# Layer 0 attention: exponentials kept whole, values in four column tiles, row sums by additions

## What was changed

The exponentials are no longer split. Each tile goes as fp32 into four matmuls, one for each block of 128 query columns, each with the 32 latent key columns as weights, into its own 32 partitions of the bank. They are issued in bursts, after steps 3, 7, 10 and 12 of a pair. The ring of exponentials grows to eight buffers. Row sums no longer come out of these matmuls: GpSimd adds up ten of a pair's tiles (nine additions) and VectorE three (two additions), and eight small matmuls per pair against a column of ones finish the sums beside the outputs. ScalarE copies the gathered values in four pieces. The latent keys of the first batch are computed by quadrant, as those of later batches are, and are then put in place by copies on ScalarE and VectorE.

```diff
@@ -113,10 +113,10 @@
         k0 = kT_hl
         k_hl0 = [take("r", 512, at=wkv_at + (2 + i) * KT * HD) for i in range(2)]
-        v0 = v_hl
+        v0 = spare(v_at, 2, TT, LKV)
         q0 = [qT_hl[i // 2][:, (i % 2) * 2:(i % 2) * 2 + 2, :].rearrange("p h s -> p (h s)") for i in range(4)]
-        p_hi = [pT_hl[0][:, i, :] if i < 3 else uT_hl[0].rearrange("p h s -> p (h s)") for i in range(4)]
-        p_lo = [pT_hl[1][:, i, :] if i < 3 else uT_hl[1].rearrange("p h s -> p (h s)") for i in range(4)]
+        sum_pool, sum_dve = [[spare(pT_at + (2 * n + i) * 512, 512) for i in range(2)] for n in range(2)]
+        fold = spare(pT_at + 6 * 512, LKV)
         ctx_f = [spare(i * KT * NKP, KT, NKP) for i in range(2)]
         wqk_f = spare(wo_at, BLK0, GRP, P)
         wqk_hl = [take("r", BLK0, GRP, P, at=wq_at + i * BLK0 * GRP * P) for i in range(2)]
...
@@ -146,7 +146,7 @@
         xb = take("f", QT, D)
         xs = [xb] + [take("f", QT, D, at=mask_at + i * QT * D) for i in range(B - 1)]
         nat = take("f", QT, D)
-        p_f += [spare(xnT_at + KT * S + i * 512, 512) for i in range(2)]
+        p_f += [spare(a + i * 512, 512) for a in (xnT_at + KT * S, pT_at + 4 * 512) for i in range(2)]
         raw_at = top["f"]
         raw_w = take("f", 2, 1024)
         knat = take("f", 4, P)
...
@@ -307,9 +307,13 @@
         AHEAD0 = 4
-        RING0 = 6
-        WHOLE = (5, TT - 1)
+        RING0 = 8
+        VALUES_AT = (3, 7, 10, 12)
+        SUMS_BY_VECTOR = (5, 6, 12)
+        SUMS_BY_POOL = tuple(t for t in range(TT) if t not in SUMS_BY_VECTOR)
+        ADDS_POOL, ADDS_VECTOR = len(SUMS_BY_POOL) - 1, len(SUMS_BY_VECTOR) - 1
         MISC = 7
+        FIRST_KEYS = 4
         def quarters_until(s):
             return min(8 * ALL_PAIRS, 8 + min(s + 2, 8 + -(-8 * (s + 1) // TT)))
...
@@ -335,13 +339,18 @@
         def placed(at, s):
             return [p for p in at if at[p] == s]
-        def whole(k):
-            return k % TT in WHOLE
-
-        SPLIT_TILES = [k for k in range(STEPS0) if not whole(k)]
-
-        def split_before(k):
-            return k // TT * (TT - len(WHOLE)) + sum(1 for t in range(k % TT) if t not in WHOLE)
+        def adds_by_pool(k):
+
+            return k // TT * ADDS_POOL + max(sum(1 for t in SUMS_BY_POOL if t <= k % TT) - 1, 0)
+
+        def adds_by_vector(k):
+
+            return k // TT * ADDS_VECTOR + max(sum(1 for t in SUMS_BY_VECTOR if t <= k % TT) - 1, 0)
+
+        def adds_with(k):
+
+            tiles, adds = (SUMS_BY_VECTOR, adds_by_vector) if k % TT in SUMS_BY_VECTOR else (SUMS_BY_POOL, adds_by_pool)
+            return adds(k) + (k % TT == tiles[0])
         ROWS_IN = {t: 3 + t for t in range(EARLY)}
         ROWS_X = {t: 1 + t for t in range(EARLY)}
...
@@ -592,15 +601,15 @@
         def k0_products(b):
-            return 4 + b
+            return b + 1
         def k0_halves(b):
-            return 4 + 5 * (b - 1) + 1
+            return 5 * b + 1
         def k0_done(n):
-            return n + 1 if n < 4 else k0_halves(n // 4) + n % 4 + 1
+            return k0_halves(n // 4) + n % 4 + 1
         XNT0 = 2 * (B - 1)
...
@@ -666,8 +675,10 @@
                 load_wqk(k)
             for b in range(1, B):
                 sp.dma_start(xs[b], rows_of(x[b])).then_inc(dma_x[b], 16)
-            for dst, src in ((wvu_sb[:, :, 0:LKV], wvu.rearrange("p (h d) -> p h d", d=LKV)), (norm_w, norms)):
-                sp.dma_start(dst, src).then_inc(dma_const, 16)
+            for g in range(4):
+                sp.dma_start(wvu_sb[LKV * g:LKV * (g + 1), :, 0:LKV],
+                             wvu[0:LKV].rearrange("p (h d) -> p h d", d=LKV)).then_inc(dma_const, 16)
+            sp.dma_start(norm_w, norms).then_inc(dma_const, 16)
             load_ctx(1)
             sp.wait_ge(pool_fill, 1)
             rows_all = xs_d.rearrange("r q p c -> p (r q) c")
...
@@ -883,10 +894,16 @@
                 pool.wait_ge(pool_tmp, tmp_n)
                 return pool.tensor_tensor(dst, mid[:, 0:n], half_exp[:, 0:n], ALU.pow)
-            def low0(k):
-                i = split_before(k)
-                pool.wait_ge(act_h0, i + 1)
-                pool.tensor_tensor(p_lo[i % 4], p_f[k % RING0], raw(p_hi[i % 4]), ALU.subtract).then_inc(pool_l0, 1)
+            def sum0(k):
+                p, t = divmod(k, TT)
+                i = SUMS_BY_POOL.index(t)
+                pool.wait_ge(act_e, k + 1)
+                if i == 1 and p >= 2:
+                    pool.wait_ge(pe_y0, p - 1)
+                if i > 1:
+                    pool.wait_ge(pool_a0, adds_by_pool(k) - 1)
+                left = p_f[(k - t + SUMS_BY_POOL[0]) % RING0] if i == 1 else sum_pool[p % 2]
+                pool.tensor_tensor(sum_pool[p % 2], left, p_f[k % RING0], ALU.add).then_inc(pool_a0, 1)
             def wqk_low(k):
                 pool.wait_ge(act_wqk, k + 1)
...
@@ -928,12 +945,12 @@
             for k in range(BLK0):
                 wqk_low(k)
             for k in range(STEPS0):
-                if not whole(k):
-                    low0(k)
+                if k % TT in SUMS_BY_POOL[1:]:
+                    sum0(k)
                 for n in placed(ROOT_AT, k):
-                    pool.wait_ge(pool_l0, split_before(k + 1))
+                    pool.wait_ge(pool_a0, adds_by_pool(k))
                     root_of_variance(n)
-            pool.wait_ge(pool_l0, len(SPLIT_TILES))
+            pool.wait_ge(pool_a0, ADDS_POOL * ALL_PAIRS)
             bias(0)
             bias(1)
             root_of_variance(6)
...
@@ -1232,48 +1249,38 @@
                     pe.wait_ge(act_u0, p)
                 if t == 0 and p % PAIRS == 0:
                     pe.wait_ge(act_v0, 4 * (p // PAIRS) + 4)
-                keys = v0[p // PAIRS % 2][0:n, t, :]
-                if whole(k):
-                    pe.wait_ge(act_e, k + 1)
-                    pe.matmul(ps[:, Y, :], raw(keys), p_f[k % RING0][0:n], start=t == 0,
-                              stop=t == TT - 1).then_inc(pe_av0, 1)
-                else:
-                    i = split_before(k)
-                    pe.wait_ge(pool_l0, i + 1)
-                    pe.matmul(ps[:, Y, :], keys, p_hi[i % 4][0:n], start=t == 0, stop=False)
-                    pe.matmul(ps[:, Y, :], keys, p_lo[i % 4][0:n], start=False,
-                              stop=t == TT - 1).then_inc(pe_av0, 1)
+                pe.wait_ge(act_e, k + 1)
+                for g in range(4):
+                    ins = pe.matmul(ps[LKV * g:LKV * (g + 1), Y, 0:P], v0[0:n, p // PAIRS % 2, t, :],
+                                    p_f[k % RING0][0:n, g * P:(g + 1) * P], start=t == 0, stop=t == TT - 1)
+                ins.then_inc(pe_av0, 1)
             def outputs0(p):
                 misc_free(("Y", p))
                 pe.wait_ge(act_u0, p + 1)
                 if p == 0:
-                    pe.wait_ge(dma_const, 32)
+                    pe.wait_ge(dma_const, 80)
+                pe.wait_ge(pool_a0, ADDS_POOL * (p + 1))
+                pe.wait_ge(dve_a0, ADDS_VECTOR * (p + 1))
                 w = LKV + 1
                 for q in range(QT):
                     for j in range(2):
-                        e = 2 * q + j
-                        ins = pe.matmul(ps[:, MISC, e * w:(e + 1) * w], u0[:, j * S + q * P:j * S + (q + 1) * P],
-                                        wvu_sb[:, 2 * (p % PAIRS) + j, :], start=True, stop=True)
+                        e, g = 2 * q + j, 2 * j + q
+                        qs = slice(g * P, (g + 1) * P)
+                        pe.matmul(ps[:, MISC, e * w:e * w + LKV], u0[:, qs], wvu_sb[:, 2 * (p % PAIRS) + j, 0:LKV],
+                                  start=True, stop=True)
+                        pe.matmul(ps[:, MISC, e * w + LKV:(e + 1) * w], sum_pool[p % 2][:, qs], ones[:, 0:1],
+                                  start=True, stop=False)
+                        ins = pe.matmul(ps[:, MISC, e * w + LKV:(e + 1) * w], sum_dve[p % 2][:, qs], ones[:, 0:1],
+                                        start=False, stop=True)
                 ins.then_inc(pe_y0, 1)
-            def keys0(n, c, bank, ks):
-
-                b = n // 4
-                c0, w = CHUNKS0[c]
-                for k in ks:
-                    pe.wait_ge(dma_ctx[b % 2][k], 16 * (b // 2 + 1))
-                    ins = pe.matmul(ps[:, bank, 0:w], wdkv_sb[:, k, :], ctx_f[b % 2][:, k, c0:c0 + w],
-                                    start=k == 0, stop=k == KT - 1)
-                if ks[-1] == KT - 1:
-                    ins.then_inc(pe_k0, 1)
-
-            def keys_by_quadrant(b, k):
+            def keys_by_quadrant(b, k, bank):
                 pe.wait_ge(dma_ctx[b % 2][k], 16 * (b // 2 + 1))
                 for c, (c0, w) in enumerate(CHUNKS0):
-                    ins = pe.matmul(ps[LKV * c:LKV * (c + 1), MISC, 0:w], wdkv_sb[:, k, 0:LKV],
+                    ins = pe.matmul(ps[LKV * c:LKV * (c + 1), bank, 0:w], wdkv_sb[:, k, 0:LKV],
```

(92 more changed lines are left out.)

## The computation

```python
C_q = Q @ Wq_d                                   # Q: layer-normed x, (4, 256, 512); Wq_d: (512, 64)
C_kv = K @ Wkv_d                                 # K: ctx_4096, (4, 1601, 512); Wkv_d: (512, 32)
CqWqk = (C_q @ W_qk).reshape(b, n, H, LKV)       # H = 16, LKV = 32
scores = jnp.einsum('bnhl,bkl->bhnk', CqWqk, C_kv) / jnp.sqrt(LKV)
attn = jax.nn.softmax(scores, axis=-1)
V_up = (C_kv @ Wv_u).reshape(b, nkv, H, HD)
out = jnp.einsum('bhnk,bkhd->bnhd', attn, V_up)
```

## The kernel as it stood

| | |
|---|---|
| median of 3 runs | 3633.24 us (3632.39 to 3635.38) |
| profiled execution: time, span | 3630.95 us, 3629.2 us |
| busy over the whole span | TensorE 97%, VectorE 68%, ScalarE 59%, GpSimd 41% |
| busy in 300 to 400 us of the span | TensorE 97.35 us, VectorE 70.96, ScalarE 89.72, GpSimd 85.03 |
| granted TensorE clock in 300 to 400 us | 1.00 of full speed |
| chain that ended last, by engine | TensorE 92%, VectorE 3%, GpSimd 2% |

### One profiled run, no edit

One profiled execution on the slowest core, in us unless ns is written; L12 is line 12 of the kernel. 1 busy time (PEld: TensorE's weight loads), 2 busy tenths in 40 slices (PEclk: granted clock), 3 DMA queues, 4 the chain that ended last, 5 costly groups with the idle time before them and its releaser, 6 DMA issues.

```text
span 3629.2 us, 76980 instructions
## 1 busy us (share of the span) xinstructions
PE 3513.8 (97%) x24448; PEld 3199.0 (88%) x24448; DVE 2456.5 (68%) x5035; ACT 2153.1 (59%) x5208; POOL 1492.9 (41%) x1943
## 2 busy tenths in 40 slices
PE   7999998999999999999999999999999999989995
PEld 5677775899999999999999999999999999978995
DVE  5767774676777777667777776676777766766555
ACT  4889894455555565555556555555655555545773
POOL 4789897322223232222234222222422222265555
PEclk9999999999999999999999999999999999999998
DMA  9970000210011210110112001001210010127887
GB/s 359 364 250 1 37 1 18 83 35 29 29 30 44 79 42 29 35 29 29 37 52 77 29 29 35 29 29 42 90 35 29 29 35 29 53 90 245 284 278 253
DMA packets 99003, 302.01 MB, mean 83 GB/s; under 512 B 12064, under 2 KB 12064, under 8 KB 98080
## 3 DMA queue, kind: packets, MB, share of 16 engines
q1 hardware_dynamic: 93728, 283.29, 23.4%
q0 software_dynamic: 5120, 16.78, 1.4%
HBM read 233.97 MB, written 100.14 MB: 92 GB/s over the span
## 4 chain that ended last, share of the span: by engine, by line
PE 92%; DVE 3%; POOL 2%; issue 1%; ACT 1%; DMA 0%; POOLq 0%; DVEq 0%; ACTq 0%; SPq 0%
PE ps L1121 66%; PE ps L1481 10%; PE ps L1243 2%; PE ps L1203 2%; PE ps L1224 2%; PE ps L1244 2%; PE ps L1592 1%; PE ps L1238 1%; PE ps L1607 1%; DVE arena_f L2299 1%; PE ps L1390 1%; PE ps L1736 1%; PE ps L1257 1%; ACT arena_r L1794 1%; POOL arena_r L889 1%
## 5 line engine op out<-in xcount | busy, mean ns | idle before, releaser
L1121 PE MATMUL ps<-arena_r 128*128 128x256 f32 (+3 forms) x17364 | 2686.4, 308 | 7.7 <-DVE arena_r L2209 3.9
L1121 PEld LDWEIGHTS ps<-arena_r 128*128 128x128 f32 (+1 forms) x17364 | 2358.5, 188 | 148.2 <-issue 9.6
L2209 DVE TENSOR_TENSOR arena_r<-ps,arena_r 128x512 fp32r<-128x512 f32 (+4 forms) x1515 | 790.5, 530 | 504.3 <-ACT arena_r L1794 502.7
L1794 ACT ACTIVATE arena_r<-ps 128x512 fp32r<-128x512 f32 (+5 forms) x1591 | 725.2, 474 | 644.0 <-PE ps L1481 351.4
L2257 DVE CUSTOM_DVE_ANT_0 arena_f<-ps,arena_f 128x801 f32<-128x801 f32 (+1 forms) x512 | 523.0, 1022 | 134.6 <-PE ps L1121 110.2
L859 POOL CAST arena_r<-arena_f 128x512 fp32r<-128x512 f32 x194 | 119.8, 617 | 1046.6 <-PE ps L1121 885.0
L1481 PE MATMUL ps<-arena_f 128*128 128x128 f32 (+1 forms) x3328 | 502.3, 273 | 7.4 <-DVE arena_r L2209 5.6
L1942 ACT ACTIVATE arena_f<-arena_f 128x1601 f32<-128x1601 f32 x256 | 417.4, 1632 | 114.2 <-DVE arena_f L2261 113.6
L1794 ACT ACTIVATE arena_r<-arena_f 128x512 fp32r<-128x512 f32 (+1 forms) x741 | 383.6, 540 | 41.3 <-DVE arena_f L2812 35.4
L1481 PEld LDWEIGHTS ps<-arena_f 128*128 128x128 f32 (+1 forms) x3328 | 385.0, 140 | 10.6 <-DVE arena_r L2209 7.0
L2299 DVE TENSOR_REDUCE arena_f<-ps 128x1 f32<-128x800 f32 (+1 forms) x256 | 251.9, 990 | 133.0 <-PE ps L1203 129.3
(11 more groups left out here) (196 smaller groups left out, 3093.4 us busy)
## 6 DMA issues: line engine op xcount, KB each, us to landing
xs_d<-arena_f SPq DMA_DIRECT2D x33, 1024.0 KB, 14.0
arena_f<-in_wq SPq DMA_DIRECT2D x66, 512.0 KB, 3.6
arena_f<-in_wo SPq DMA_DIRECT2D x64, 512.0 KB, 3.7
spare<-in_ctx_t SPq DMA_DIRECT2D x32, 800.5 KB, 8.8
arena_f<-in_wg SPq DMA_DIRECT2D x32, 512.0 KB, 4.9
arena_f<-in_wd SPq DMA_DIRECT2D x32, 512.0 KB, 3.7
arena_f<-in_wu SPq DMA_DIRECT2D x31, 512.0 KB, 5.8
arena_f<-xs_d SPq DMA_DIRECT2D x31, 512.0 KB, 4.2
```

What stands on the lines that cost most here:

```text
L1121: ins = pe.matmul(dst, left[a], right[c], start=start and n == 0, stop=stop and n == len(parts) - 1)
L1794: return act.activation(dst, src, ACT.Copy, **kw)
L2209: return dve.tensor_tensor(dst, src, raw(hi), ALU.subtract)
```

## Expected

TensorE and VectorE alike were to bound the new pair at 13.5 us instead of 14.91; 1.4 us times 32 pairs is 45 us, with prologue and tail unchanged: 3588 us, range 3552 to 3625 us.

## Measured

The kernel now needs 1.6% more time.

The kernel became slower: 3695.20 us (3687.39 to 3696.66, 4 runs) against 3634.31 us (3632.39 to 3637.20, 4 runs), a ratio of 1.0162 with a 95% interval of 1.0150 to 1.0174. The range given, 3552 to 3625 us, does not hold it.

The account below looks back on a forecast made before the run.

Parts of the forecast that it names:

- the gain from the values and from TensorE's waits: Pair loop on TensorE: value matmuls 2.9 us a pair less, and its short waits for GpSimd gone.
- The clock was no term of the sum: TensorE in the pair loop: instructions priced at a granted clock of 1.00, with no term for a fall.
- The sums' own time: Row sums on TensorE: eight more matmuls per pair, 16 records with full weight loads, add about 1.9 us a pair.
- The gain from the column tiles: Value matmuls on TensorE: 0.3 us a tile, 3.9 us for 13 tiles instead of 6.8, 2.9 us less.
- The strongest rival of the prediction: Value tiles held by eight weight loads, 0.6 us each, 7.8 us a pair: about 3725 us; chance of slower 0.11.
- TensorE's short waits go: Pair loop: TensorE, busy for 97%, loses its short waits for GpSimd; new pair 13.5 us.

## Review

### Why the prediction was wrong

The prediction said 3588 us, a gain of 45 us; the kernel took 3695.20 us, a loss of 61 us.

**Main cause.** The eight row-sum matmuls of each pair cost more than the new form of the values brings. With one small matmul in the place of these eight the changed kernel took 3611.53 us, 22 us less than before; with them it takes 3695.20 us. These 84 us fall into two parts, which a run with the sums taken against 92 columns of ones instead of one tells apart (3657.95 us): 46 us are the time of the matmuls with the clock mostly up, and 37 us are TensorE's clock, which falls when they have a single column. The prediction knew the first part and had it at 61 us. It missed by 107 us because it left the clock out, 37 us, and, the larger part, because it put the gain from the values and from TensorE's waits at 3.3 us a pair, 106 us, where the run without the sums gained 22 us. The sums themselves came 15 us cheaper than it had them.

**The clock was no term of the sum. This step failed, by 37 us.** The prediction priced every TensorE instruction by rows at a granted clock of 1.00. In the changed kernel the clock stood at 0.51 for 3.5 us behind each of the two runs of output and sum matmuls that were looked at; a burst of four value tiles took 1.75 us there instead of 1.01. From 60 to 540 us of the span the mean clock went from 1.00 to 0.89. The Trainium skill ("TensorE: Matmul & The Clock Gate", "Part 1: The HAM clock gate") says that the array's clock is either 1.2 or 2.4 GHz and follows how busy the array has been. The trace agrees on the two levels, with 1.00 in one stretch and 0.51 in the next, of which nearly all is the lower level. Busy time as the profile counts it did not tell of the fall: TensorE was busy for 3.50 of 3.50 us ahead of it.

In steady pairs the single column is the reason: with 92 columns, or with the sum matmuls left out, such a pair keeps 1.00 although its column tiles still come in bursts. What is left of the lower level in these two runs (mean clock 0.95 and 0.94) lies at the start and end of the loop and in pairs that take in other work, such as the keys of the next batch, behind stretches in which TensorE stood still for part of the time. With eight such narrow matmuls added to the kernel before, whose values do not go in column tiles, the mean clock was 0.95; beside the column tiles they bring it down further.

**The sums' own time was about right.** The prediction put eight more matmuls at 1.9 us a pair, 61 us over 32 pairs. The runs show 46 us, or 1.58 us in a steady pair at full clock, 15.47 against 13.89, with one matmul of 0.22 us standing in for the eight in the run without them: 1.8 us a pair, as an estimate. Eight narrow matmuls added to the kernel before made its steady pair 16.83 us long instead of 14.92. An output matmul with its two sums mostly takes 0.67 us, six records at 0.11 us, whether the sums have one column or 92. The Trainium skill (the same page, "LDWEIGHTS (loading the stationary operand)") says that a weight load takes its number of columns divided by 1.2, in ns; for 128 columns that gives 107 ns, an estimate with which the pace of 0.11 us agrees.

**The gain from the column tiles was right in kind.** The prediction put a value tile at 0.3 us, 3.9 us a pair. A burst of four tiles took 1.01 us, 0.25 us a tile, and a burst adds about 0.1 us at either end (the scores behind it keep 0.33 us where others keep 0.23). A pair's values so take about 4.2 us: its four bursts, of four, three, two and four tiles in the pair looked at, last 3.4 us together, and their ends add 0.8. The strongest rival of the prediction, that the short tiles are held by their weight loads at 0.6 us a tile, did not happen; the slower outcome that it described came by another way. The Trainium skill (the same page, "Part 3: Packing small matmuls — row/col tiling") says that matmuls at different tile positions run at the same time; the trace agrees, with 32 records in 1.01 us.

**"TensorE's short waits go" was the other step that failed, and the larger one.** The prediction took the new pair to be the larger of TensorE's and VectorE's sums, 13.5 us, with some 0.4 us of waits of TensorE gone from it. With the clock kept up by the 92 columns a steady pair still took 15.47 us, 2.0 us more, 63 us over 32 pairs. Of these 2.0 us some 1.6 are waits, as an estimate: 1.17 us that came and 0.4 us that were not there to go. The first of these stretches is a pair of the kernel before, the second one of the kernel with 92 columns: length, busy time (and count) of TensorE, its weight loads, VectorE, ScalarE and GpSimd, granted clock, DMA share and GB/s.

```profile
309.14:324.05 14.91, 14.91 (x72) 11.54 (x71) 10.64 (x14) 14.05 (x27) 13.98 (x12) 1.00 0.00 1
306.82:322.29 15.47, 14.30 (x169) 11.18 (x168) 11.81 (x15) 9.76 (x21) 12.08 (x9) 1.00 0.00 1
```

In the steady pair before there was no idle time to win: TensorE was busy for all 14.91 us, and the mean of 97% came from a pair that also forms the keys of the next batch. In the new pair it stood still for 1.17 us: 0.85 us at the transposes of the row maxima, behind VectorE, and 0.32 us behind ScalarE's exponentials. Without the sum matmuls it stood still about as long, 1.30 us of 13.90. Where TensorE waited, 313 to 320 us, VectorE was busy for 6.52 of 7 us; TensorE had 5.83. With the transposes ordered three steps later the kernel took 3653.22 us, hardly less than 3657.95, and the waits stood at the scores and the maxima instead. With VectorE's two additions per pair left out it took 3633.54 us, 24 us less, although VectorE was busy for only 74% of the middle of the loop; the wait at the transposes fell only from 0.85 to 0.57 us. Each engine is short of its limit on average, and between bursts they take turns at being late. Part of VectorE's lateness is its small minimum of 128x4 elements, 0.32 us in the median before and 1.16 us with the 92 columns, close to the length of one addition on GpSimd (1.28 us). The Trainium skill ("SBUF — State Buffer", "Terms") says that VectorE and GpSimd arbitrate for a shared pair of ports, which one holds for its full instruction while the other blocks; the row fits that, but no run here took GpSimd's additions away, so it is not shown.

**What stays open.** The 24 us that leaving out VectorE's additions gave back are found in part, 0.27 us in each steady pair and 6 us in two pairs at the start of the last batch. What lowers the clock outside the steady pairs in the kernel without the sum matmuls was not tried; waiting alone may not be it, as the kernel before, busy for 2.09 of 4 us in one stretch, kept 1.00 there.

### What to carry to other kernels

A matmul with one moving column cost as much here as one with 92, 0.11 us a record, and a run of such matmuls lowered the clock of what stood behind it; before moving a reduction out of a matmul's spare column into matmuls of its own, price both, and compare against taking the sum along. When one engine is relieved, do not take the next largest sum as the new time: look at the order in which the engines wait for each other in each stretch. A share of busy time over a long stretch does not say what one pair has to win: read the waits in the pair itself. Widening the moving side from one column to 92 was free here and gave back 37 us.

### What was not expected of the hardware

- The sum matmuls with 92 columns took as long as with one (2.60 us for the twelve matmuls of a pair's outputs and sums), and the kernel became 37 us faster by doing more arithmetic.
- In the changed kernel the clock fell only after the run of narrow matmuls, with TensorE busy throughout: in 302.0 to 305.5 us it was 1.00, in 305.5 to 309.0 us it was 0.51, so that the loss shows at other lines than its cause.
- In the kernel before with eight narrow matmuls added the clock stayed at 1.00 behind the run that was looked at (308 to 312 us), and its mean over the loop was 0.95: the fall does not come in every pair.
- Four fp32 column tiles of 128 columns keep 0.25 us, about the 0.23 us of a single fp32r matmul of 512 columns.
